# Global attention of a vision tower: where the query-key maxima stand in TensorE's order

## The diff under test

Each group had one pair of maxima between its energies and its value products, and the other two or three behind its value products. Now all three or four stand behind the value products. The number and the order of the pairs are the same. `bank_order` and the numbering of the jobs walk the new list, so banks are dealt out anew.

```diff
@@ -348,11 +348,10 @@
                 work += [("E", j, GROUP * r + k) for k in range(GROUP)]
                 if r == GROUPS - 1 and j + 1 < UNITS:
                     work += [("T", j + 1, 0), ("T", j + 1, 1)]
-                work += pairs(1)
                 if r == 0 and j >= 1:
                     work += [("F", j - 1, 0)]
                 work += [("V", j, GROUP * r + k) for k in range(GROUP)]
-                work += pairs(per_group[g] - 1)
+                work += pairs(per_group[g])
             return work + [("F", UNITS - 1, 0)]
```

## The program it belongs to

```python
def _L0_attn_ref(x, Wq, Wk, Wv):
    q = jnp.einsum('bnd,ed->bne', x, Wq)
    k = jnp.einsum('bnd,ed->bne', x, Wk)
    v = jnp.einsum('bnd,ed->bne', x, Wv)
    energy = jnp.einsum('bqd,bkd->bqk', q, k)
    scaling = jnp.asarray(x.shape[-1] ** (-0.5), x.dtype)
    att = jax.nn.softmax(energy, axis=-1) * scaling
    out = jnp.einsum('bqk,bkv->bqv', att, v)
    return out
...
h = h + _L0_attn_ref(_layernorm(h, axis=-1), L0_attn_Wq, L0_attn_Wk, L0_attn_Wv)
```

## Where the time went without the edit

| | |
|---|---|
| time, median of 3 runs | 1142.71 us (1141.96 to 1147.38) |
| time of the profiled execution | 1141.34 us |
| its span | 1139.5 us |
| granted TensorE clock, mean | 0.964 of full speed |
| TensorE matmul busy | 1033.0 us (91%) |
| VectorE busy | 791.4 us (69%) |
| ScalarE busy | 678.1 us (60%) |
| value products, L982 | 2000 matmuls, 437 ns each |
| energies, L971 | 1702 + 298 matmuls, 301 and 303 ns each |
| matmuls of the maxima, L932 | 514 + 86, 392 and 394 ns each |
| maxima on VectorE, L1289 | 514 + 86, 684 ns each |
| exponentials, L727 | 851 + 149, 550 and 548 ns each |

### One profiled run, no edit

One profiled execution on the slowest core, in us unless ns is written; L12 is line 12 of the kernel. 1 busy time (PEld: TensorE's weight loads), 2 busy tenths in 40 slices (PEclk: granted clock), 3 DMA queues, 4 the chain that ended last, 5 costly groups with the idle time before them and its releaser, 6 DMA issues.

```text
span 1139.5 us, 25268 instructions
## 1 busy us (share of the span) xinstructions
PE 1033.0 (91%) x10019; PEld 621.1 (55%) x10019; DVE 791.4 (69%) x1644; ACT 678.1 (60%) x1504; POOL 218.6 (19%) x289
## 2 busy tenths in 40 slices
PE   4699998369999999999999999999999999999991
PEld 3577777224455455545555455545554556678881
DVE  5589999577766776766766766676676662237785
ACT  3678897126566665665666556666656667355540
POOL 3255544200000000000000000000000000016775
PEclk9899999669999999999999999999999999999996
DMA  9810000100000000000000000000000000001222
GB/s 140 102 19 4 3 3 3 30 8 1 1 2 1 1 1 1 1 2 1 1 1 2 1 1 2 1 1 1 1 1 2 1 1 1 1 1 41 58 58 75
DMA packets 50540, 16.40 MB, mean 14 GB/s; under 512 B 46008, under 2 KB 50168, under 8 KB 50424
## 3 DMA queue, kind: packets, MB, share of 16 engines
q1 hardware_dynamic: 50210, 14.38, 7.8%
q10 hardware_dynamic: 214, 0.41, 0.1%
HBM read 11.51 MB, written 6.49 MB: 16 GB/s over the span
## 4 chain that ended last, share of the span: by engine, by line
PE 66%; DVE 15%; ACT 9%; issue 6%; POOL 1%; SPq 1%; DMA 1%; ACTq 0%; DVEq 0%; POOLq 0%
PE banks L982 24%; PE bank L971 16%; PE bank L932 6%; ACT scr L727 5%; DVE scr L1289 4%; DVE scr L1197 3%; PE banks L971 3%; PE bank L1034 3%; PE bank L1046 3%; PE bank L961 2%; ACT scr L677 1%; PE bank L1075 1%; PE banks L932 1%; PE bank L856 1%; PE banks L819 1%
## 5 line engine op out<-in xcount | busy, mean ns | idle before, releaser
L727 ACT ACTIVATE scr<-bank,sc 128x320 f32<-128x320 f32 x851 | 384.7, 550 | 138.5 <-PE bank L971 136.6
L1289 DVE TENSOR_REDUCE scr<-bank 128x1 f32<-128x512 f32 x514 | 328.0, 684 | 164.9 <-PE bank L932 134.2
L982 PE MATMUL banks<-scr,xv 128*64 128x320 f32 x2000 | 291.3, 437 | 0.0
L971 PE MATMUL bank<-scr,xt 128*128 128x320 f16 x1702 | 280.8, 301 | 8.4 <-DVE scr L1289 3.3
L971 PEld LDWEIGHTS bank<-scr,xt 128*128 128x128 f16 x1702 | 147.5, 98 | 122.5 <-DVE scr L1289 30.0
L982 PEld LDWEIGHTS banks<-scr,xv 128*64 128x64 f32 x2000 | 135.0, 136 | 119.8 <-ACT scr L727 15.7
L543 POOL TENSOR_TENSOR ln_s<-ln_s,nhalf 128x5 f32<-128x5 f32 x50 | 58.8, 1177 | 731.4 <-DVE ln_s L1107 662.3
L932 PE MATMUL bank<-xt,scr 64*128 64x512 f16 x514 | 104.8, 392 | 12.3 <-DVE scr L1289 5.3
L727 ACT ACTIVATE scr<-banks,sc 128x320 f32<-128x320 f32 x149 | 81.6, 548 | 30.3 <-PE banks L971 30.2
L1289 DVE TENSOR_REDUCE scr<-banks 128x1 f32<-128x512 f32 x86 | 58.9, 684 | 28.4 <-PE bank L932 28.3
L1197 DVE TENSOR_SCALAR scr<-scr,cs 128x320 f32<-128x320 f32 x160 | 72.1, 498 | 1.6 <-ACT scr L656 1.6
(11 more groups left out here) (213 smaller groups left out, 1306.8 us busy)
## 6 DMA issues: line engine op xcount, KB each, us to landing
scr<-in_x SPq DMA_DIRECT2D x6, 756.0 KB, 8.6
tokens<-scr SPq DMA_DIRECT2D x20, 160.0 KB, 2.0
out<-tokens SPq DMA_DIRECT2D x55, 56.0 KB
scr<-in_x SPq DMA_DIRECT2D x2, 476.0 KB, 7.6
scr<-in_W SPq DMA_DIRECT2D x3, 256.0 KB, 3.8
scr<-in_x SPq DMA_DIRECT2D x2, 280.0 KB, 5.9
cs<-in_cst ACTq DMA_DIRECT2D x1, 342.0 KB, 4.3
wt<-in_wts SPq DMA_DIRECT2D x1, 297.5 KB, 4.0
```

The source lines that it names most:

```text
L727: a.activation(p32[g % NP][:, HF * hf:HF * hf + HF], out_bank("E", i, k, hf)[:, 0:HF], ACT.Exp, scale=sc[:, 1:2]).then_inc(S["exp_ready"], 1)
L971: l = t.matmul(bk_[:, 0:HF], xt[:, kt * 128:kt * 128 + 128], q[i % 3][:, HF * hf:HF * hf + HF], start=j == 0, stop=j == 1)
L982: l = t.matmul(bank[4][64 * hf:64 * hf + 64, 0:HF], xv[:, kt, :], p32[s % NP][:, HF * hf:HF * hf + HF], start=k == 0, stop=k == TILES - 1)
L1289: v.tensor_reduce(mxk[i % 2][:, n // NKC, k:k + 1], out_bank("M", i, n, side)[:, 0:KC], AX.X, ALU.max).then_inc(S["job_used"], 1)
```

## On the chip

Slower: a run takes 1.7% more time than it did.

| | before | after |
|---|---|---|
| time, median | 1143.21 us (1141.96 to 1147.38, 4 runs) | 1163.53 us (1162.34 to 1164.66, 4 runs) |
| span of the profiled execution | 1139.5 us | 1160.5 us |
| granted TensorE clock, mean | 0.964 | 0.964 |
| the same, in the global attention | 1.00 | 1.00 |

The ratio is 1.0171 (95% interval 1.0142 to 1.0200): slower by 20.3 us, inside the range, near the forecast of 1167. The granted clock is the same in both kernels, so it has no part in the difference. The kernel after has one line less, so its energies are L970, its values L981, its matmuls of the maxima L931, the maxima on VectorE L1288 and the exponentials L726.

A forecast was written before the change was run, and what follows sets the result against it. TensorE was taken to set the pace in the global attention, stopped in the energies by unread banks. 22 us for steady groups and 2 us for early ones gave 1142.7 + 24 = 1167 us, range 1148 to 1184 us.

The forecast's parts named there:

- The bound: Global attention: TensorE sets the pace, almost never idle for long, stopped inside the energies only by banks VectorE or ScalarE hasn't read.
- What is removed: The pair of maxima between energies and value products, a step of 0.32 us on the chain of waits.
- What is added: Batch behind the values: six results fill six of seven banks; energies start with one free bank, not three, awaiting VectorE more.
- The size of the steady groups: About 86 groups with three pairs, 17 stretches of five, each 1.3 us longer: 22 us.
- The size of the early groups: First seven groups, with four pairs: eight results into seven banks wait again, an estimated 2 us in all.
- The strongest way to the other side: Normalisation and image sums stop delaying maxima, energies wait no longer, 0.32 us saved in some 90 groups: about 1130 us.

## Looking back

### Why the prediction was right, and by luck in two terms

The main cause of the measured outcome: with all three pairs of maxima behind the values, six of the seven rotating PSUM banks wait for VectorE when the energies begin, and TensorE waits for them bank by bank. The weight loads of the energies waited 33.7 us for the maxima before the change and 83.2 us after. When VectorE read only 128 of the 512 columns of each result (281 ns instead of 684) and nothing else was changed, the loss shrank from 20.3 us to 6.7 us (1124.85 us in the old order, 1131.57 in the new one). With the banks also dealt out at build time for such short reads, the loss turned into a gain of 31 us: 1111.10 us in the old order, 1079.96 in the new one. TensorE's matmuls are the same in all of these kernels.

**The bound.** The prediction said that TensorE sets the pace and is stopped in the energies by banks not yet read. That held: of all waits of the energies' weight loads, those for the maxima grew most. The old order dealt over six banks instead of seven, with nothing else changed, took 43 us more in its one run, so banks are as scarce as was said.

**What is removed.** A pair of 0.32 us between energies and values, in some 90 groups, about 30 us. It is gone from the trace, and the value products start straight behind the energies. The gain of 31 us with short reads isn't this term measured alone, though the numbers are alike: the same pair costs 0.22 us in the batch (0.60 us for four matmuls, 0.82 for six), so that 0.10 us a group, some 9 us, is TensorE's own saving. The rest is waits that go with the pair. In the old order with short reads and their dealing, its weight loads waited 31.3 us for exponentials; in the new one the pair doesn't wait for them, but the values wait 31.3 us instead of 19.1.

**What is added.** A fourth to a sixth result in the batch. The prediction took four reads at 2.48 us as the measure, so that energies would be held longer. In a plain group the chain goes through two maxima for 1.29 us before the energies' long run, and from batch to batch it takes 6.93 us instead of 6.84. Over 40 late groups the time from the start of energies to the start of the next kind of work grew on TensorE from 123.6 to 135.8 us, by 12.2, and that of the query projections by 2.1; the maxima, the products that put them into the queries, and the closings of units together shrank by 7.5. The sum is +6.7 us. So the loss stands in the energies, as was said.

**The size of the steady groups.** This is the term that was mis-sized. It compared an early stretch of five groups (40.31 us), which had three pairs behind the values already, with a late stretch that had two (37.43), took off 0.32 us for each pair in the middle and got 1.3 us for five groups. Measured: 37.03 to 37.91 us, +0.88, in all 14.8 us instead of 22. Two slips went against each other. The late stretch that was read held a sum over a whole image on VectorE:

```profile
649.98 2.89 DVE L1328 TENSOR_REDUCE acc<-xw 128x64 f32<-128x1600 f32 x1
```

It delays the maxima behind it and makes that unit 0.4 us longer than others, so the term came out 0.4 us too small. And the price of a middle pair was too low: five groups with three pairs behind the values take 40.31 us with a pair in the middle and 37.91 without, which is 0.48 us a pair instead of 0.32, so the term came out 0.8 us too large. Together: 1.3 + 0.4 - 0.8 = 0.9 us. The early stretch had no normalisation on VectorE and the late one had, so 0.48 is rather too low than too high. That the term missed by a third only was luck.

The average also hides what happens. The group in which the maxima go into the queries became shorter by 0.24 us (7.43 to 7.19); there the pair in the middle had waited 0.38 us for an exponential. The group with the rest of the maxima grew by 0.61 (7.01 to 7.62).

**The size of the early groups.** The seven with four pairs were put at 2 us in all, an estimate without a row, and cost 4.4 us (56.70 to 61.10). Eight results for seven banks stop TensorE inside the batch: its matmuls of maxima waited there 3.6 us in seven waits, and not once before the change. This error ran against the one above, and the sum of 24 us came near the 20.3 measured.

**The strongest way to the other side.** It was that the normalisation and the image sums no longer delay maxima, that the energies wait no longer than now, and that the saved pair remains, for about 1130 us. The first was seen for the image sums: the three units that have one lost 0.5 to 0.7 us and the others 0.9. It is too small, since it touches three units of twenty. The second failed, by the 33.7 and 83.2 us above.

**What was not the cause.** Not TensorE's own cost of a longer batch, since a pair there costs 0.22 us against 0.32 standing alone. With short reads and the old dealing the new order was still 6.7 us slower, which looked like such a cost; it went when the dealing counted on short reads, and with it the energies' waits for exponentials, 81.5 us with the old dealing and 0.2 with the new. So these 6.7 us came from which banks the energies were given. With full reads, too, the dealing was made anew, by a model with measured step lengths: the new order then took 1159.74 us, 3.8 us less of a loss of 20.3. Whether a still better dealing would save more wasn't tested.

Each result of a pair has a bank of its own, and its two matmuls of 64 rows run side by side, 0.38 us each but 0.22 for both in a batch. The Trainium skill, "TensorEngine Tiling (Array Packing)", section "Gotcha 1: PSUM Pressure", says that different row tiles write to different banks and can't use the same one at the same time. The kernel keeps to this, as every pair takes two banks; no run here tried one bank for both. The same page, section "PSUM Bottleneck", warns that after a fourfold speedup of TensorE by tiling, reading PSUM out may become the limit. Here two matmuls side by side are enough for it within a batch: a pair is written in 0.22 us, and its two reads in a row take 1.29 us.

What stays open: how the loss splits between waits for VectorE and the waits of the energies for ScalarE, which grew too (18.0 us before, 44.1 after), since each shifts the other.

### What to carry to other kernels

Where several producers' results rotate through few PSUM banks, look at bank time as well as engine time before ordering the work: count how many banks are held by the slow reader at the moment when the steady consumer of banks starts. A small batch between two long stages that costs TensorE 0.3 us can be cheaper than the same work in one larger batch, because it spreads the slow reads under a stage that needs no banks. When a read becomes shorter the best order may flip, as here, and a dealing of banks fixed at build time has to be made anew with it: with short reads alone the new order lost 6.7 us, with the dealing it won 31.

### What the runs showed of the hardware that was not expected

One bank fewer out of seven cost 43 us of 1143 (one run), twice what the reordering cost. And one number in the build-time dealing, 205 for 607 ns, was worth 51.6 us (1131.57 to 1079.96 us) once reads were short, in the new order, and 13.8 us in the old one (1124.85 to 1111.10 us), while under full reads a dealing by measured step lengths gave 3.8 us. A likely reason, which no run singles out: a dealing can choose only where banks lie free.
